# Gated cross-attention with experts on one core: pieces built a batch ahead, eight heads normalised at once

## What was changed

The pieces of a whole batch are built at once, one batch ahead, in two buffers by the parity of the batch (`odd`); keys are read straight from `cs`, with no copy into `kin`. GpSimd takes over the copy into `vcat` and the addition to x (`residual`). Outputs of two units share one bank and are normalised together, `tanh(g)` included. TensorE's `second` moves behind `scores_t(.., 1)`. At the start GpSimd takes the power first, VectorE builds the first queries (`build_q0`), ScalarE casts the masks, and constants first needed later are set inside batch 0. The attention loop is unrolled.

```diff
 @block.gpsimd
+            def make_v(b, odd):
+                if not isinstance(b, int) or b > 1:
+                    pool.wait_ge(av_done, UPB * (b - 1)).then_inc(pool_passed, 1)
+                g.tensor_scalar(vcat[:, odd, :, :, 0:DH]..., cs[:, tiles(b), :]..., 1.0, 1.0, ALU.mult, ALU.mult)
...
+            def residual(b, pair):
+                m = 2 * b + pair
+                pool.wait_ge(o_read, m + 1)
+                columns = slice(pair * 2 * HPU * DH, (pair + 1) * 2 * HPU * DH)
+                rows = xs[:, tiles(b), columns].rearrange("p n (u c) -> p u n c", u=2)
+                g.tensor_tensor(rows, onorm[:, pair, :, :].rearrange("p (u n) c -> p u n c", u=2), rows,
+                                ALU.add).then_inc(x1_ready, 1)
...
-            build_k(0, 0)
-            power(0)
-            build_q(0, 0)
-            build_k(0, 1)
+            power(0)
+            pool.wait_ge(c0_in, 16)
+            pool.wait_ge(krows_set, 1)
+            build_k(0, 0)
+            make_v(0, 0)
...
-            def body(b):
+            def body(b, odd):
                 for j in range(UPB):
-                    if j == 0 and exists(b):
-                        build_q(b, 1)
-                        if exists(b + 1):
-                            power(b + 1)
+                    if j == 0 and exists(b + 1):
+                        build_k(b + 1, 1 - odd)
+                        power(b + 1)
                     if j == 1 and exists(b + 1):
-                        build_k(b + 1, 0)
+                        build_q(b + 1, 1 - odd)
+                    if j % 2 == 1 and exists(b - 1):
+                        residual(b - 1, j // 2)
                     if j == 2 and exists(b + 1):
-                        build_q(b + 1, 0)
-                    if j == 3 and exists(b + 1):
-                        build_k(b + 1, 1)
-            batches(pool, body)
+                        make_v(b + 1, 1 - odd)
+            for b in range(B):
+                body(b, b % 2)
 
             for group in range(len(STAT_GROUPS) - 1):
                 power2(group)
                 normalise(group)
                 if group in (0, 2):
                     low_weights(group // 2)
+                if group in (3, 4):
+                    residual(B - 1, group - 3)
 @block.vector, body
                     if exists(b):
                         maximum(b, j, 0)
+                    if isinstance(b, int) and b == B - 1:
+                        tile_stats_2(j)
                     if j == 1 and exists(b + 1):
-                        variance(b + 1)
+                        make_qhat(b + 1)
+                    if exists(b):
+                        maximum(b, j, 1)
                     if exists(pb):
                         second_q(pb, pj)
-                    if j == 0 and exists(b + 1):
-                        make_kin(b + 1)
-                        tile_stats(b + 1, 0)
-                    if isinstance(b, int) and b == B - 1:
-                        tile_stats_2(j)
-                    if j == 2 and exists(b + 1):
-                        make_qhat(b + 1)
-                    if j == 3 and exists(b):
-                        for half in range(HALVES):
-                            make_v(b, half)
                     if exists(b):
-                        maximum(b, j, 1)
...
-                        v.tensor_tensor(onorm[...], o[:, :, :, 0:DH], rsum[...], ALU.mult).then_inc(o_read, 1)
+                        v.scalar_tensor_tensor(onorm[:, oj // 2, ...], o[:, :, :, 0:DH]..., tg[:, 0:1], rsum[...],
+                                               ALU.mult, ALU.mult).then_inc(o_read, 1)
                     if j == 0 and exists(b + 1):
+                        tile_stats(b + 1, 0)
                         tile_stats(b + 1, 1)
+                        merge_stats(b + 1)
+                        variance(b + 1)
+                    if isinstance(b, int) and b == 0:
+                        late_constants(j)
...
-                        v.scalar_tensor_tensor(xs[:, tiles(ob), columns], onorm[:, :, :], tg[:, 0:1],
-                                               xs[:, tiles(ob), columns], ALU.mult, ALU.add).then_inc(x1_ready, 1)
 @block.tensor, body
                     if exists(b):
                         scores(b, j, 0)
-                    if exists(pb):
-                        second(pb, pj)
                     if exists(eb):
                         scores_t(eb, ej, 0)
...
                     if exists(eb):
                         scores_t(eb, ej, 1)
+                    if exists(pb):
+                        second(pb, pj, odd if j > 0 else 1 - odd)
                     if exists(ab):
                         values(ab, aj, odd if j == UPB - 1 else 1 - odd)
```

More of the change, by code:

```diff
@@ L324, in batches, with repeated @@
         def batches(eng, body):
+            for b in range(B + 1):
+                body(b, b % 2)
+        def repeated(eng, body):
             body(0)
@@ L369, in _, with parts @@
             g = nc.gpsimd
-            def parts(b, half, src, rest, cat, places, step, built):
+            def parts(b, v, rest, cat, places, step, built):
                 high, middle, low = places
-                v = src[:, half, :, :].rearrange("p n (h d) -> p (n h) d", d=DH)
-                rows = cat[:, half, :, :, :].rearrange("p n h r -> p (n h) r")[:, :, 0:QK].rearrange(
-                    "p h (c d) -> p h c d", d=DH)
+                rows = cat.rearrange("p n h r -> p (n h) r")[:, :, 0:QK].rearrange("p h (c d) -> p h c d", d=DH)
                 def at(first, stride, copies):
@@ L383, in copy @@
                     return g.tensor_scalar(at(*where), value.unsqueeze(2).to_broadcast(
-                        [P, TPB * HPH, where[2], DH]), 1.0, 1.0, ALU.mult, ALU.mult)
-                n = 3 * (HALVES * b + half)
+                        [P, TPB * H, where[2], DH]), 1.0, 1.0, ALU.mult, ALU.mult)
+                n = 3 * b
                 copy(high, v).then_inc(step, 1)
@@ L394, in parts, with tiles, build_q, build_k @@
                                 ALU.subtract).then_inc(built, 1)
-            def build_q(b, half):
-                if not isinstance(b, int) or b > 0:
-                    pool.wait_ge(t2_done, UPB * (b - 1) + 2 * half + 2).then_inc(pool_passed, 1)
-                pool.wait_ge(qhat_ready, b + 1).then_inc(pool_passed, 1)
[L400 to L406, removed]
+            def tiles(b):
+                return bass.ds(TPB * b, TPB)
+            def build_q(b, odd):
+                if not isinstance(b, int) or b > 1:
+                    pool.wait_ge(t2_done, UPB * (b - 1)).then_inc(pool_passed, 1)
+                pool.wait_ge(qhat_ready, b + 1).then_inc(pool_passed, 1)
+                parts(b, qhat[:, :, :].rearrange("p n (h d) -> p (n h) d", d=DH), qrest, qcat[:, odd, :, :, :],
+                      ((0, 1, 3), (3, 1, 2), 5), q_step, q_built)
+            def build_k(b, odd):
+                if not isinstance(b, int) or b > 1:
+                    pool.wait_ge(t_done, UPB * (b - 1)).then_inc(pool_passed, 1)
+                if isinstance(b, int) and b == 1:
+                    pool.wait_ge(cr_in, 16)
+                parts(b, cs[:, tiles(b), :].rearrange("p n (h d) -> p (n h) d", d=DH), krest, kcat[:, odd, :, :, :],
+                      ((1, 2, 3), (2, 2, 2), 0), k_step, k_built)
+            def make_v(b, odd):
+                if not isinstance(b, int) or b > 1:
+                    pool.wait_ge(av_done, UPB * (b - 1)).then_inc(pool_passed, 1)
+                g.tensor_scalar(vcat[:, odd, :, :, 0:DH].rearrange("p n h d -> p (n h) d"),
+                                cs[:, tiles(b), :].rearrange("p n (h d) -> p (n h) d", d=DH), 1.0, 1.0,
+                                ALU.mult, ALU.mult).then_inc(v_ready, 1)
             def power(b):
@@ L483, in experts @@
                     g.tensor_tensor(hid[:, slot, :], u[:, slot, :], spreadc[:, slot, :], ALU.mult).then_inc(hid_done, 1)
-            batches(pool, experts)
+            repeated(pool, experts)
         @block.vector
@@ L530, in make_qhat, with build_q0 @@
                 dve.wait_ge(rstd_ready, b + 1)
-                wait(dve, q_built, HALVES * b)
+                wait(dve, q_built, b)
                 for n in range(TPB):
-                    last = v.tensor_scalar(qhat[:, :, n, :], xs[:, bass.ds(TPB * b + n, 1), :].rearrange(
-                        "p n (f e) -> p (n f) e", f=HALVES), mv[:, n, 0:1], rstd[:, n:n + 1], ALU.subtract, ALU.mult)
+                    last = v.tensor_scalar(qhat[:, n, :], xs[:, bass.ds(TPB * b + n, 1), :].rearrange("p n d -> p (n d)"),
+                                           mv[:, n, 0:1], rstd[:, n:n + 1], ALU.subtract, ALU.mult)
                 last.then_inc(qhat_ready, 1)
[L537 to L541, removed]
+            def build_q0():
+                rows = qcat[:, 0, :, :, :].rearrange("p n h r -> p (n h) r")[:, :, 0:QK].rearrange(
+                    "p h (c d) -> p h c d", d=DH)
```

(93 more changed lines are left out.)

81 lines of the change are left out of this document (29 added, 52 removed).

## The computation

```
x = x + tanh(g_xattn) * attention(layernorm(x), ctx, ctx)   # 8 batches, 256 tokens, width 128, 16 heads of 8, causal ALiBi
x = x + tanh(g_ffn) * experts(layernorm(x))                 # 16 routed experts (2 per token) and a shared one, SiLU gates
```

## The kernel as it stood

| | |
|---|---|
| median of 3 runs | 275.73 us (273.96 to 276.04) |
| the profiled execution | 275.54 us, span 273.7 us |
| PE busy | 241.3 us (88%) |
| DVE busy | 226.6 us (83%) |
| ACT busy | 157.1 us (57%) |
| POOL busy | 129.6 us (47%) |
| 85 to 100 us: PE, DVE, POOL busy | 12.90, 13.90, 6.68 of 15.00 us |
| 130 to 145 us: PE, DVE, POOL busy, granted TensorE clock | 12.19, 13.06, 10.05 of 15.00 us, 0.77 |

### Profiler output for the unedited kernel

One profiled execution on the slowest core, in us unless ns is written; L12 is line 12 of the kernel. 1 busy time (PEld: TensorE's weight loads), 2 busy tenths in 40 slices (PEclk: granted clock), 3 DMA queues, 4 the chain that ended last, 5 costly groups with the idle time before them and its releaser, 6 DMA issues.

```text
span 273.7 us, 8792 instructions
## 1 busy us (share of the span) xinstructions
PE 241.3 (88%) x2772; PEld 174.5 (64%) x2776; DVE 226.6 (83%) x751; ACT 157.1 (57%) x303; POOL 129.6 (47%) x228
## 2 busy tenths in 40 slices
PE   8497988888899889989696889999999999999994
PEld 3244555555555555645454537888979897989892
DVE  4668899899999899999978789979797887979642
ACT  1133766676676677758676636465555465646552
POOL 1736436552653545354756712535453444445351
PEclk9889999999999999999869999999999999999999
DMA  7990000000000000000000000000000000000000
GB/s 218 269 225 2 5 2 4 2 1 2 0 0 0 0 0 0 0 0 0 2 0 4 2 0 1 4 1 19 2 22 0 19 0 19 0 19 19 0 22 19
DMA packets 12562, 6.20 MB, mean 23 GB/s; under 512 B 4521, under 2 KB 12284, under 8 KB 12540
## 3 DMA queue, kind: packets, MB, share of 16 engines
q1 hardware_dynamic: 12246, 5.48, 8.2%
q10 hardware_dynamic: 294, 0.44, 0.5%
HBM read 4.87 MB, written 1.05 MB: 22 GB/s over the span
## 4 chain that ended last, share of the span: by engine, by line
DVE 49%; PE 25%; issue 15%; POOL 3%; DVEq 3%; ACT 2%; DMA 1%; POOLq 0%; SPq 0%; ACTq 0%
DVE negmax L552 12%; DVE negmax L559 4%; PE bank_av L1272 4%; DVE q2T L548 3%; DVE u L879 3%; DVE qcat L774 2%; PE bank_t L1043 2%; DVE choice L714 2%; PE bank_av L1155 2%; DVE qcat L763 2%; PE bank_t L1250 2%; DVE choice L726 2%; PE bank_t L1069 2%; PE bank_s L1030 1%; DMA cs<-ctx_in 1%
## 5 line engine op out<-in xcount | busy, mean ns | idle before, releaser
L914 ACT ACTIVATE prob<-bank_st 128x768 f32<-128x768 f32 x64 | 52.4, 818 | 42.1 <-PE bank_st L1085 42.1
L483 POOL TENSOR_TENSOR hid<-u,spreadc 128x256 f32<-128x256 f32 x64 | 47.1, 740 | 60.6 <-DVE u L879 45.3
L552 DVE TENSOR_REDUCE negmax<-bank_s 128x6 f32<-128x768 f32 x64 | 60.7, 948 | 7.1 <-PE bank_s L1059 6.3
L1272 PE MATMUL bank_av<-hid,w 128*128 128x256 f32 x144 | 45.0, 395 | 0.8 <-POOL hid L483 0.2
L995 ACT ACTIVATE s<-bank_t,bcol 128x256 f32<-128x256 f32 x48 | 22.8, 475 | 31.8 <-PE bank_t L1252 31.8
L908 ACT COPY qkT<-bank_t 128x1024 bf16<-128x1024 bf16 x32 | 32.2, 1007 | 9.4 <-PE bank_t L1043 9.2
L879 DVE SCALAR_TENSOR_TENSOR u<-bank_t,bcol,s 128x256 f32<-128x256 f32 x48 | 23.1, 481 | 14.3 <-ACT s L995 14.1
L1250 PE MATMUL bank_t<-xTh,w13h 128*128 (+1 forms) x96 | 34.2, 356 | 0.3 <-ACT spreadc L1009 0.2
L1252 PE MATMUL bank_t<-xTh,w13l 128*128 (+1 forms) x96 | 27.1, 282 | 0.0
L1251 PE MATMUL bank_t<-xTl,w13h 128*128 (+1 forms) x96 | 26.9, 281 | 0.0
L1069 PE MATMUL bank_t<-identb,qcat 128*128 128x128 bf16 x128 | 13.0, 226 | 14.4 <-DVE qcat L774 14.0
(11 more groups left out here) (154 smaller groups left out, 653.0 us busy)
## 6 DMA issues: line engine op xcount, KB each, us to landing
w<-We_in SPq DMA_DIRECT2D x3, 512.0 KB, 5.5
y_out<-outb SPq DMA_DIRECT2D x8, 128.0 KB, 1.8
xs<-x_in SPq DMA_DIRECT2D x1, 896.0 KB, 7.2
cs<-ctx_in SPq DMA_DIRECT2D x1, 896.0 KB, 9.7
spreadf<-spread_in SPq DMA_DIRECT2D x1, 512.0 KB
maskf<-masks_in ACTq DMA_DIRECT2D x1, 320.0 KB, 4.0
w<-ws_in SPq DMA_DIRECT2D x3, 64.0 KB, 4.1
xs<-x_in SPq DMA_DIRECT2D x1, 128.0 KB, 2.9
```

The costliest lines, as they stand in the source:

```text
L483: g.tensor_tensor(hid[:, slot, :], u[:, slot, :], spreadc[:, slot, :], ALU.mult).then_inc(hid_done, 1)
L552: v.tensor_reduce(negmax[:, j % 2, 2 * a:2 * a + 2, :], bank_s[:, :, 0:3 * P].rearrange("p h (n s) -> p h n s", s=P), AX_X, ALU.max, negat ...
L914: s.activation(prob[:, j % 2, 2 * a:2 * a + 2, :], bank_st[:, :, 0:3 * P], ACT.Exp).then_inc(exp_done, 1)
L1272: last = mm(ps_y, w2[:, k, :], hid[:, k % SLOTS, :], start=k == 0, stop=k == RCH, skip_group_check=True)
```

## On the chip

New time over old: 1.058, so slower.

The changed kernel took 292.59 us (median of 4 runs, 290.04 to 294.57) against 275.88 us before: a ratio of 1.058, 95% interval 1.047 to 1.069. It is slower by about 16 us, where 271 us had been forecast. The profiled run has a span of 289.7 us against 273.7 us.

The account below looks back on a forecast made before the run. The prediction took VectorE and TensorE to hold each other in the steady attention. It summed 7 (steady batches) + 2 (start) + 3.5 (last batch) - 8 (drain) = 4.5 us saved, so about 271 us, range 263 to 279.

Parts of the forecast that it names:

- the gain in the steady batches: Steady attention: 14.6 us a batch through less VectorE work and no wait inside TensorE's work, 1.15 saved in each of six: 7 us.
- the term for batch 0: First attention batch: the forecast sum held no term for it, a forecast difference of 0 us.
- the size of the drain: Last reduce to the end: GpSimd's in-order normalising and weight instructions start only after the last unit, giving back 8 us.
- The start and the last batch: Start: first power no longer behind keys, 2 us; last batch: weights' low parts off the maxima, 3.5 us saved.
- The strongest way to the other side: Whole kernel: idle gap and GpSimd waits eat the steady gain, drain's 8 us stay, 280 us; slower by over 1% 0.18.

## Looking back

### Why the prediction was wrong

The main cause of the slowdown is the order of GpSimd's list at the end of the attention, on which the experts' start depends. From the last of VectorE's score reduces to the end (the drain) the kernel took 145.0 us after the change and 130.3 us before, 14.7 us more; the next largest loss is 7.5 us in batch 0, and 7.1 us were gained at the start and in the last batch. Moving GpSimd's normalisations of batches 0 to 3, with the two long weight instructions, back among the last batch's units brought the kernel from 291.85 to 285.06 us. Moving only the two additions to x for batch 7 behind the normalisations of batches 0 to 6 brought it to 285.63 us. With both of these, with fills moved from VectorE to GpSimd and with the transposes called `second` back in their old place, the drain was 130.4 us and the kernel took 273.43 us; the fills and `second` alone had left the drain at 146.4 and 146.0 us.

The forecast span (273.7 - 4.5 us) was 20.5 us short of the measured one, and three of its steps failed by about as much each: the gain in the steady batches (7 us forecast, 0.9 us lost), the term for batch 0 (none, 7.5 us lost) and the size of the drain (8 us forecast, 14.7 us lost). The start and the last batch came out 1.6 us better than forecast.

**The drain: right in kind, and half in size.** The prediction said that GpSimd's in-order work for x would start only after the last unit, which gives back 8 us. The late start alone, put into the kernel before as one more wait, lengthened the drain by 7.5 us, so what it named was sized well. What it left out is that two more additions stand in the middle of the same list. They wait for outputs of batch 7, and TensorE transposes these outputs only behind tokens that wait for GpSimd's normalisation. So GpSimd stood still 1.53 and 3.26 us, each time with the next normalisation behind it, and TensorE's and GpSimd's waits took turns. The prediction counted GpSimd's list as about 22 us of work and did not ask what its items wait for. The last power came 28.6 us after the last reduce, against 16.8 us before. It was 24.3 us with the late start alone, and 25.6 us in the changed kernel with the two additions moved.

Another 3.0 us of the 14.7 us lies between the last power and the experts: 11.9 us against 8.8 us. There TensorE was busy 11.19 of 11.87 us at a mean granted clock of 0.75, behind two stretches of 4 us in which it was busy 1.63 and 1.89 us. Before the change, and again with the two additions moved, the clock was 1.00 there and the part took 8.8 us. TensorE also had 56 instead of 48 to 50 matmuls there, and no run separates the two. The clock was low once more in 148 to 156 us (0.58 and 0.50), where TensorE was busy 2.4 of 8 us; what that cost was not measured by itself.

**Batch 0: a term that was missing.** The sum held nothing for the fills (constants written over a buffer) moved from the start into batch 0. Two of them, 1.34 and 1.76 us long on VectorE, stood in front of a reduce for which TensorE waited 2.87 and 2.99 us. The granted clock was 0.50 in 20 to 22 us, after the first of these idle stretches, and 0.50, 0.50 and 0.51 in 30 to 36 us, after the second; in 36 to 38 us it was 1.00 again. The batch took 22.73 us against 15.25 us. With four fills on GpSimd in its idle time at the start, batch 0 took 16.36 us at the full clock, and the kernel 286.64 us instead of 291.85 us. Before the change the fill of cT took the same 1.76 us, but ahead of the first scores, and VectorE was idle for 1.94 us more before its first reduce, so there it cost nothing (timeline of VectorE before):
```profile
10.19 1.76 DVE L847 MEMSET cT<- 128x2048 f32 x1 [0.38 <-issue]
...
15.30 0.96 DVE L552 TENSOR_REDUCE negmax<-bank_s 128x6 f32<-128x768 f32 x1 [1.94 <-PE bank_s L1059]
```
The Trainium skill, TensorE: Matmul & The Clock Gate, Part 1, says that the array runs at 1.2 GHz after it was idle and at 2.4 GHz while busy, and that these are the two states. By that rule, the trace agrees: 30 to 34 us has 0.50 and 36 to 38 us 1.00, and the 0.64 of 28 to 32 us is the mean of a stretch with 0.78 and then 0.50 in its halves.

**The steady attention: the gain was forecast from work removed, and the path did not follow.** I took 1.15 us a batch, 7 us in six batches, from 2.3 us less work on VectorE. Of this, 1.1 us a batch shows as less busy time (14.80 us in one steady batch before, 13.72 us after), since in the timeline neighbouring instructions overlap, and a subtraction shown below grew longer. And batches 1 to 6 took 96.76 us instead of 95.90 us. VectorE idled 7.9 us before its reduces in 60 to 120 us, against 1.2 us before. After the change two reduces of a unit start 1.58 us apart, and they still did so when nothing stood between them: the first reduce takes 0.96 us, and the scores can be made again only after it. In the steady batches before, it was 1.49 to 1.71 us, with the copy of the transposed queries (`q2T`) between them. Putting `second` and this copy back gave only 1.1 us over six batches, and in the kernel with all four repairs the six batches took 95.69 us.

Where the rest went can be read from the units. Unit 0 of a batch (its first four heads, from reduce to reduce) lasts 4.68 us against mostly 3.8 to 3.9 us before, and the other three together 11.4 us against 11.8 to 12.5 us. Over the six batches unit 0 lost 4.3 us and the other three gained 3.4 us. It lasts about 4.68 us in the profile of every variant of the changed kernel. Unit 0 has the statistics of the next batch in one row before the reduce, where they had been spread over units 0 and 1:
```profile
86.53 0.54 DVE L807 TENSOR_TENSOR qcat<-negmax,qcat 128x8 bf16<-128x8 f32 x1
...
86.96 0.47 DVE L528 BATCH_NORM_STATS2 stats<-xs 128x6 f32<-128x128 f32 x2
...
87.59 0.25 DVE L533 BATCH_NORM_AGGREGATE mv<-stats 128x2 f32<-128x6 f32 x2 [0.16 <-DVE stats L528]
...
87.88 0.17 DVE L540 TENSOR_SCALAR var<-mv 128x2 f32<-128x2 f32 x1
87.95 0.95 DVE L575 TENSOR_REDUCE negmax<-bank_s 128x6 f32<-128x768 f32 x1
...
89.05 0.29 PE L1053 MATMUL bank_s<-maskb 64*128 64x128 bf16 x4 [1.39 <-DVE negmax L575]
```
VectorE is busy nearly all this time, and TensorE idles 1.39 us (this is the timeline of the changed kernel). The first of these rows shows the other loss, the wait for GpSimd's instructions, which were longer (0.67 us for a subtraction of pieces where it had been 0.43 us): the subtraction that ends the splitting of the maxima took 409 ns on the average in 60 to 120 us against 275 ns before, and 165 ns at its shortest. For the 24 units that is about 24 x 0.13 = 3 us of VectorE's time, an estimate from these rows; how much of it is on the path, and how the loss divides between the two, no run took apart. The Trainium skill, SBUF — State Buffer, Who interferes with whom, says that a VectorE instruction with two inputs in SBUF contends with a GpSimd instruction that reads SBUF, and that the port pair they share is an exclusive lock. By that rule, the trace agrees: in the kernel with all four repairs the min of two tensors, 0.16 us at other places, started at 129.88 us and ended at 132.07 us, and GpSimd's instruction of 2.62 us, from 129.42 us, ended at 132.04 us. The 2.39 us at 132.69 us in the kernel before is the same min, which the prediction called an add.

**The last batch and the start: right.** Without the two long GpSimd instructions beside the maxima the last batch took 13.08 us instead of 16.97 us, 3.9 us less, where 3.5 us had been forecast; the late start alone in the kernel before gave the same, 12.8 us. The start to the first reduce fell by 3.2 us, forecast 2 us: with the power first, the normalised queries were begun at 5.62 us instead of 8.81 us. These are gains of the change, but the first is only lent: the long instructions ran in the drain instead, where nothing hides them. In the runs that moved them back, the last batch took 15.9 and 16.3 us.

The strongest way to the other side had been named as 280 us, from the idle gap and GpSimd's waits with the drain at 8 us. The idle gap and a drain loss were indeed there; what it lacked as well were batch 0 and the second half of the drain.

### What to carry to other kernels

When work is moved to another engine, walk that engine's list to the end of the stage and ask of every moved item what it waits for and what stands behind it. Two additions of 0.45 us in the middle of a list on which the next stage depends cost several us, and moved behind the work that others waited for they gave 6.2 us back. Here a fill was free only where its engine had nothing to do; put it by the idle time in the trace, not by when its result is first needed. And work taken from a busy engine can be worth nothing where two engines hand one buffer back and forth: here VectorE was busy 1.1 us less a batch, and six batches took 0.9 us more.

### What the runs showed of the hardware

GpSimd fills as fast as VectorE here: 1.38 against 1.34 us for 128x1536 float32 values, 1.80 against 1.76 us for 128x2048. I had not expected the two to be so close.

A single idle stretch of TensorE of 2.99 us was followed by more than 4 us at half the clock, in work that filled TensorE wholly (4.00 of 4 us busy). So the loss can be more than the stretch: taking fills off VectorE's path, the two long ones 3.1 us together, gave 5.2 us in the kernel's time.

The two-tensor min on VectorE, 0.16 us by itself, took 2.19 us beside a GpSimd instruction of 2.62 us on two tensors and ended 0.03 us after it.
